# Causal attention on one core: where the mask of the diagonal blocks is added

**Trace summary.** How to read it: one execution, slowest core, us unless ns; L and a number is a source line. 1 busy time by engine, 2 the same in 40 slices (tenths; PEclk the granted TensorE clock), 3 DMA queues, 4 the chain that set the end, 5 groups by cost and what they waited for, 6 DMA issues and landing times. The chain is left out here.

```text
span 1283.1 us, 21371 instructions
## 1 busy us (share of the span) xinstructions
PE 981.0 (76%) x8174; PEld 575.3 (45%) x8174; DVE 773.7 (60%) x2243; ACT 564.3 (44%) x1016; POOL 335.8 (26%) x194
## 2 busy tenths in 40 slices
PE   5885999898898997998997999648998888405500
PEld 3553644444444444444444444425666666405500
DVE  3785375777756875767676883136666655501287
ACT  2300254664445662546653557326665555101122
POOL 4511016700136502147102100102000000077273
PEclk9997999999999999999999999978999998557855
DMA  9799650285610590700774200171003000354444
GB/s 314 191 293 241 100 96 1 76 119 57 121 34 2 135 114 16 140 2 33 143 76 72 51 3 2 50 212 33 17 18 148 2 1 2 60 118 143 154 122 117
DMA packets 93397, 116.24 MB, mean 91 GB/s; under 512 B 10670, under 2 KB 70903, under 8 KB 93168
## 3 DMA queue, kind: packets, MB, share of 16 engines
q1 hardware_dynamic: 83808, 102.50, 36.2%
q10 hardware_dynamic: 6416, 6.30, 1.7%
q0 software_dynamic: 3072, 6.07, 1.6%
HBM read 81.10 MB, written 35.68 MB: 91 GB/s over the span
## 5 line engine op out<-in xcount | busy, mean ns | idle before, releaser
L865 ACT ACTIVATE pt<-st_ps 128x1024 f32<-128x1024 f32 (+3 forms) x384 | 295.9, 810 | 210.1 <-PE st_ps L655 207.7
L1006 DVE CUSTOM_DVE_ANT_0 junk<-bank_ps,tri 128x128 bf16<-128x128 f32 (+3 forms) x512 | 244.9, 488 | 87.1 <-PE bank_ps L629 63.8
L629 PE MATMUL bank_ps<-ks,qs 96*128 96x512 bf16 (+3 forms) x619 | 200.4, 331 | 76.8 <-DVE mp L1010 29.3
L1010 DVE TENSOR_REDUCE mp<-bank_ps 128x1 f32<-128x512 f32 x256 | 176.9, 691 | 76.9 <-PE bank_ps L629 62.5
L655 PE MATMUL st_ps<-qs,ks 99*128 99x512 bf16 (+3 forms) x768 | 199.4, 326 | 0.9 <-ACT pt L865 0.7
L672 PE MATMUL o_ps<-pt,vp 128*17 128x256 f32 (+3 forms) x3072 | 182.4, 328 | 0.0
L629 PEld LDWEIGHTS bank_ps<-ks,qs 96*128 96x128 bf16 x619 | 59.6, 97 | 189.1 <-DVE mp L1010 73.6
L653 PE MATMUL st_ps<-after,ident 128*128 128x128 bf16 x512 | 102.3, 220 | 5.6 <-ACT pt L865 4.8
L490 POOL TENSOR_TENSOR xn<-xn,sw 128x512 f32<-128x512 f32 x16 | 20.3, 1267 | 306.6 <-DVEq L1052 306.6
L672 PEld LDWEIGHTS o_ps<-pt,vp 128*17 128x17 f32 x3072 | 68.3, 97 | 69.8 <-issue 33.1
L655 PEld LDWEIGHTS st_ps<-qs,ks 99*128 99x128 bf16 x768 | 74.0, 98 | 39.8 <-ACT pt L865 2.6
(11 more groups left out here) (222 smaller groups left out, 1678.2 us busy)
## 6 DMA issues: line engine op xcount, KB each, us to landing
qk_scratch<-part SPq DMA_DIRECT2D x16, 768.0 KB, 3.6
qs<-qk_scratch SPq DMA_DIRECT2D x96, 128.0 KB, 9.0
ks<-qk_scratch SPq DMA_DIRECT2D x96, 128.0 KB, 9.4
xn<-in_x SPq DMA_DIRECT2D x6, 1024.0 KB, 8.8
pt<-in_w_t SPq DMA_DIRECT2D x5, 1024.0 KB, 10.9
xb<-in_x SPq DMA_DIRECT2D x4, 1024.0 KB, 11.0
x<-xn SPq DMA_DIRECT2D x4, 1024.0 KB, 5.4
b_x<-x SPq DMA_DIRECT2D x32, 128.0 KB, 2.8
```

The lines of the kernel that those rows point to most:

```text
L629: last = nc.tensor.matmul(bank, queries, ks[g][0:SROWS, j, k0:k0 + keys], start=True, stop=True)
L865: nc.scalar.activation(pt[:, s % PT_BUFS, 2 * h:2 * h + 2, off:HALF], st_ps[:, h, :, off:HALF], ACT.Exp, scale=DH ** -0.5).then_inc(exp_do ...
L1006: ins = nc.vector.tensor_tensor_reduce(out=junk[:, turn % 2, 0:keys], in0=bank_ps[:, turn % 2, 0:keys], in1=tri[:, HALF - keys:HALF], scal ...
L1010: ins = nc.vector.tensor_reduce(mp[:, row, 1:2], bank_ps[:, turn % 2, 0:keys], AX.X, ALU.max)
```

**Old kernel.**

| what | value |
| --- | --- |
| time, median of 3 runs | 1288.76 us (1286.76 to 1296.15) |
| profiled execution: its time, its span | 1284.93 us, 1283.1 us |
| TensorE products busy (8174) | 981.0 us, 76% |
| VectorE busy (2243) | 773.7 us, 60% |
| ScalarE busy (1016) | 564.3 us, 44% |
| mask products on TensorE (512) | 102.3 us busy, 220 ns each |
| score products for the exponential (768) | 199.4 us busy, 326 ns each |
| exponentials on ScalarE (384) | 295.9 us busy, 810 ns each |
| row maxima of chunks on VectorE (512 instructions with mask, 256 without) | 244.9 + 176.9 us busy |

**Reference program.**

```python
scores = jnp.einsum('bhtd,bhsd->bhts', q, k)
causal = jnp.tril(jnp.ones((t, t), dtype=bool))
mask = jnp.where(causal, 0.0, -jnp.inf)
probs = jax.nn.softmax((scores + mask) / jnp.sqrt(jnp.float32(dh)), axis=-1)
out = jnp.einsum('bhts,bhsd->bhtd', probs, v)
```

**Modification.** The product of identity and mask goes, and the score product starts its own sum. VectorE waits for the scores of a pair of heads, adds the mask in place to the two 128x128 diagonal blocks in PSUM, and signals ScalarE, which in diagonal steps waits for that signal. In VectorE's list the two sums of a step stand behind the first and the second chunk of that step.

```diff
+        DIAGONAL = 2 * sum(step[3] for step in STEP)
...
                 for i in range(2):
                     j = 2 * h + i
-                    if diagonal:
-                        nc.tensor.matmul(st_ps[:, h, i, off:off + P], ident16[:], after16[:],
-                                         start=True, stop=False, skip_group_check=True)
                     last = nc.tensor.matmul(st_ps[:, h, i, off:HALF],
                                             ks[g][0:SROWS + MROWS, j, kb * P:(kb + 1) * P],
                                             qs[g][0:SROWS + MROWS, j, qh * HALF + off:(qh + 1) * HALF],
-                                            start=not diagonal, stop=True, skip_group_check=diagonal)
+                                            start=True, stop=True)
                 last.then_inc(st_full, 1)
...
-                            act.wait_ge(st_full, 2 * STEPS * G * b + (2 * STEPS * g + 2 * s + h + 1))
+                            if STEP[s][3]:
+                                act.wait_ge(masked, DIAGONAL * G * b + DIAGONAL * g + 2 * sum(step[3] for step in STEP[:s]) + h + 1)
+                            else:
+                                act.wait_ge(st_full, 2 * STEPS * G * b + (2 * STEPS * g + 2 * s + h + 1))
...
+            def mask_scores(b, g, s, h):
+
+                off = STEP[s][2]
+                dve.wait_ge(st_full, 2 * STEPS * G * b + (2 * STEPS * g + 2 * s + h + 1))
+                nc.vector.tensor_tensor(st_ps[:, h, :, off:off + P], st_ps[:, h, :, off:off + P],
+                                        after16[:].unsqueeze(1).to_broadcast([P, 2, P]), ALU.add).then_inc(masked, 1)
...
-                    for chunk in chunks_at(place, r.last):
+                    here = chunks_at(place, r.last)
+                    masks = [0, 1] if g < G and STEP[s][3] else []
+                    for n, chunk in enumerate(here):
                         chunk_maximum(r, chunk)
+                        if masks and n < 2:
+                            mask_scores(b, g, s, masks.pop(0))
+                    for h in masks:
+                        mask_scores(b, g, s, h)
```

More of the change, by code:

```diff
@@ L229, in attention @@
         EXP, PLUS, INVERSE, SILU = 1, 2, 3, 4
-        w_first = sem("w_first")
+        w_first, masked = sem("w_first"), sem("masked")
         w_in, c_in, x_in, ga_in, xg_in = sem("w_in"), sem("c_in"), sem("x_in"), sem("ga_in"), sem("xg_in")
@@ L1132, in _ @@
             dve.wait_ge(init, 1)
+            dve.wait_ge(init16, 2)
             for ch in range(CHUNKS):
```

**Effect.** New time over old: 1.0359, so slower.

The changed kernel took 1334.82 us (median of 4 runs, 1332.74 to 1337.86). The kernel before took 1291.2 us on the same chip (1286.76 to 1296.15). By these medians it is slower by 44 us, or 3.4%; the ratio of the runs is 1.0359, with a 95% interval of 1.0325 to 1.0392. The profiled execution has a span of 1332.8 us, against 1283.1.

What follows compares the result with a forecast made beforehand. The prediction took VectorE as the tightest engine in the attention loop without projections. Terms of +43 us, nothing beside projections and about -3 us gave +40 us on 1288.8 us: 1328 us, range 1300 to 1356.

Steps and rivals of the forecast that it cites:

- VectorE is the engine that has no time to give: Attention loop without projections: VectorE is the tightest engine, busy 8.42, 8.58 and 8.66 of 10 us.
- The price of a sum: VectorE, diagonal steps: one 128x256 sum in PSUM takes 0.424 us, two 0.85 us per step, 108 us in all.
- the term of 43 us: Slowdown from VectorE's sums: 0.45 us for each of 96 diagonal steps beside chunk maxima without projections.
- The hop: Diagonal steps: the exponential waits for VectorE's two sums; no separate size was given.
- The removed products: 512 mask products off TensorE: 31 us if TensorE were always waited for; about -3 us counted, in the last group.
- The places: Diagonal steps: 96 beside maxima without projections +43 us, 24 beside projections nothing, the last group's 8 about -3 us.
- The other side: Attention loop: sums fall into VectorE's waits for TensorE, half of 31 us returns, 1273 us; faster by over 1%: 0.08.
- the 31 us of product time: Mask products on TensorE: about 0.24 us per diagonal step over 128 steps, if TensorE were always waited for.

**Why the prediction was right, and where its terms were off.**

The prediction said +40 us, slower, and 1328 us in a range of 1300 to 1356. Measured were +44 us and 1334.82 us.

**VectorE is the engine that has no time to give.** This held, and it is the main cause of the outcome: 256 sums of the mask came to VectorE in a loop in which it hands back the PSUM banks that TensorE fills for the row maxima. With the mask left on TensorE, and only the same amount of work given to VectorE with nothing waiting for it, the kernel took 1313.94 us: 26 of the 44 us.

**The price of a sum.** The prediction took the record of an operation of that shape, 0.424 us, as the time that a sum takes from VectorE, 108 us in all. The record was right (428 ns), but neighbouring records overlap where VectorE does not wait: its busy time in the loop grew from 451.97 to 526.33 us, 74.4 us or 0.29 us for each sum. Of these 74 us idle time swallowed about two thirds, where the prediction let it swallow about half of 0.85 us in each diagonal step that it counted. So the term of 43 us was too large for VectorE's time alone, which cost 26. One reason is that the idle time was read from three of the busiest stretches, 1.4 us in 10: over the last round's first three groups VectorE was idle for 20.5 of 96.21 us, 2.1 us in 10, and over the third group of the second round for 9.4 of 29.15 us, 3.2 us in 10.

**The hop was named but not priced.** The prediction said that the exponential waits for the sums and gave this no term of its own. It costs some 13 us: they come on top of the 26 us for VectorE's time once the exponentials wait for the sums (1327.44 us, with the mask products still done on TensorE). With that, TensorE's waits for the exponential ahead of the mask products rose from 4.5 to 13.4 us. VectorE's own wait for the scores is little of it: with the mask on TensorE and that wait added to VectorE's equal work beside it, the kernel took 1315.7 us, within the interval of the run without the wait. The two parts together are 39 us, near the 43 us that the prediction put on VectorE's time as a whole: an overpriced term stood in for one that was missing, and that the number came out near is in part luck.

**The removed products.** The prediction gave them 3 us of gain, in the last group (its own price, 0.24 us for each of 8 diagonal steps, makes 2). Taken out alone, in the whole loop, they gave 4 us, with a ratio whose interval reaches one (0.9954 to 1.0002). Taken out in the changed kernel they gave a loss: with them kept the changed kernel took 1327.44 us, without them 1334.82. By these medians this step had the wrong sign, though the two intervals (1.0270 to 1.0322 and 1.0325 to 1.0392) only just keep apart. What goes with the loss is TensorE's granted clock, 0.95 in the loop without the products and 0.98 with them. What a lower clock costs can be read where the change touches nothing: in the four steps without a diagonal block of the fourth group of rounds 2 and 3 (a round is one batch, with 4 groups of heads and 12 steps in each). The rows give the stretch and its length, the busy time of TensorE, its weight loads, VectorE, ScalarE and GpSimd, and then the granted clock. Before:

```profile
467.57:479.63 12.06, 11.48 (x119) 4.75 (x117) 10.17 (x32) 8.34 (x9) 0.00 (x0) 1.00 1.09 119
648.93:661.03 12.10, 11.52 (x118) 4.75 (x116) 10.20 (x32) 8.34 (x9) 0.00 (x0) 1.00 1.07 116
```

And after:

```profile
490.67:505.71 15.04, 15.00 (x116) 5.64 (x115) 10.34 (x31) 8.55 (x9) 0.00 (x0) 0.71 0.91 101
683.50:699.28 15.78, 15.73 (x117) 5.72 (x115) 10.43 (x31) 8.55 (x9) 0.00 (x0) 0.68 0.81 94
```

The work is the same, TensorE is busy for 95% of the time before and all of it after, and the steps are 3.0 and 3.7 us longer. A granted clock of 0.71 over 15.04 us means 8.7 us at the lower of the two levels, 0.50, and 0.68 over 15.78 us means 10.1 us, so a microsecond there costs some 0.35 us. The traces with and without the products, cut into the loop's 16 groups, agree: in the seven groups that stood at the lower level equally long, the kernel without the products is 2.9 us shorter; in the other nine it stood there 41 us longer and is 9.2 us longer. So in the two profiled executions the clock makes up the loss and more, and the products themselves were worth a few microseconds. It is a reading of traces: no run changed the clock alone.

The prediction had no term for the clock. By the same price, as an estimate, the 65 us that the changed kernel's loop spent more at the lower level than the loop before (72 against 7 us by the clock records of the two traces) go with some 23 of its 45.5 us. The loop with VectorE's work alone had 20 us more at that level than the loop before, and the changed kernel with the products kept had 24 us more, so some 7 of the 26 us named above for VectorE's time came through TensorE's clock.

**The places.** The prediction counted nothing for diagonal steps beside projections (the next batch's, on TensorE) and 0.45 us for each of the 96 other diagonal steps with chunk maxima. A stretch of 12 steps with projections took 56.29 us before and 56.27 after. The 72 diagonal steps without projections in the first three groups of the rounds took 188.0 us before and 222.4 after, 0.48 us more for each (summed from the starts of the first score products of the steps in the two traces). The other 24 of the 96, in the fourth groups of the first three rounds, took 123.9 and 126.1 us, only 0.09 us more for each; but the 12 steps without a diagonal block of those groups went from 36.2 to 43.8 us, at the lower clock shown above. The last group went from 25.1 to 25.6 us, where the prediction had a gain of 3. The last round's first three groups, which hold 24 of the 72 steps, went from 96.21 to 104.60 us. Where VectorE has more idle time, the exponential's wait for the sum weighs more than VectorE's occupancy: the third group of the second round took 29.15 us before, 29.71 with VectorE's work alone, 31.92 once the exponentials waited and the products were kept, and 31.84 in the changed kernel. The row for VectorE's work alone:

```profile
437.39:467.10 29.71, 27.63 (x336) 13.54 (x335) 24.81 (x79) 20.07 (x27) 5.91 (x3) 1.00 0.67 139
```

VectorE is busy for 24.81 of its 29.71 us, and for 25.09 us in the changed kernel, whose group is 2.1 us longer.

**The other side.** The prediction's strongest way to a faster kernel was that the sums fall into VectorE's waits and half of the 31 us of product time comes back. The first half is partly so: two thirds of the new busy time found idle time. The second is not: taken out alone, the products were worth 4 us, and in the changed kernel the lower clock took more than that.

**What to carry to other kernels.**

Ask of each engine how much of its idle time a new piece of work can use before asking what another engine saves: here 512 products with 102.3 us of records were worth 4 us, and 74 us more of busy time on the other engine cost 26 us. Where an engine works without waiting, the distance between two starts is its price, and not the length of a record. Then price the place as well as the length: the same work between scores and exponential cost 13 us more than beside them. Taking work off an engine that waits for others bought little here, and in the changed kernel it went with a lower clock that cost more. Compare two traces where they do the same work: that is where the clock's price can be read.

**What the hardware showed that was not expected.**

TensorE's granted clock fell in the changed kernel in the middle of the loop, with TensorE at work before and after. The third group of round 1 lies partly in such a stretch. Its busy time by engine before:

```profile
248.82:277.95 29.13, 27.35 (x337) 13.63 (x336) 19.78 (x63) 20.01 (x27) 6.77 (x4) 1.00 0.71 144
```

The changed kernel, the group and the stretch:

```profile
253.62:288.76 35.14, 30.91 (x304) 12.39 (x303) 25.66 (x77) 20.82 (x27) 4.83 (x3) 0.85 0.56 110
...
250.20:260.50 10.30, 9.46 (x68) 4.00 (x71) 8.12 (x26) 6.53 (x10) 6.12 (x3) 0.50 0.61 228
```

The changed kernel with the mask products kept, the same group:

```profile
254.95:286.87 31.92, 28.27 (x336) 13.26 (x335) 24.97 (x77) 20.71 (x28) 5.71 (x3) 1.00 0.64 131
```

From 250.20 to 260.50 us the granted clock was 0.50, the lower of its two levels (1.2 GHz). The same group took 31.84 and 31.76 us in the next two rounds at 1.00 (2.4 GHz). Its 35.14 us at 0.85 hold 10.5 us at the lower level (6.9 us of this stretch and a later one), which go with some 3.3 us. What TensorE did ahead of the fall stands in the timeline (start, duration, operation, idle time before it):

```profile
248.17 0.39 PE L630 MATMUL bank_ps<-ks,qs 96*128 96x512 bf16 x1 [1.42 <-DVE mp L1018]
```

It had stood 1.42 us waiting for a maximum of VectorE, in whose list sums now stand between the maxima. In the kernel before the same wait was 1.00 us long, and the clock stayed at 1.00:

```profile
245.06 0.39 PE L629 MATMUL bank_ps<-ks,qs 96*128 96x512 bf16 x1 [1.00 <-DVE mp L1010]
```

A single wait does not settle it: at 324.51 us the kernel before had stood 1.68 us for a maximum, and the clock was 1.00 from 300 to 345 us. The Trainium skill says on its page "TensorE: Matmul & The Clock Gate", in Part 1, that "the default state is throttled, and activity releases the throttle". The traces agree so far as they go: the clock took only the levels 1.00 and 0.50, and it was lower on the whole in the kernel in which TensorE had less to do (0.95 in the loop of the changed kernel against 0.98 with the mask products kept). How much lower depended on VectorE's work: the mean clock of whole executions, averaged over the runs, fell from 0.908 to 0.903 when the mask products were taken out alone, and from 0.900 to 0.888 when VectorE did its work beside. Which waits of TensorE bring the clock down stays open.

The length of a sum in PSUM falls less than its columns: the record is 428 ns long for 256 columns and 170 ns for 8. By these two widths that is 1.04 ns per column and some 0.16 us that does not go with the width.
